# Decoder layer with routed experts: maximum of a weight matrix over partitions by TensorE, projections in halves, pipeline steps re-placed

### Which function is being tuned?

```python
B, S, D, H, E, F = 8, 256, 256, 16, 8, 1024
x = layernorm(x + self_attention(x))            # causal, 16 heads of 16, sigmoid gate on q
x = layernorm(x + cross_attention(x, ctx, mask)) # 16 heads of 16, biases
g = softmax(x @ Wr)                              # 2048 tokens x 8 experts
w, idx = top_k(g, 2); w = w / w.sum(-1)
hid = relu(x @ W1[e]); y[e] = hid @ W2[e]        # W1: 8 x 256 x 1024, W2: 8 x 1024 x 256
out = layernorm(x + sum_k w[k] * y[idx[k]])
```

### Which lines change?

The largest absolute value of a weight matrix is spread over the partitions by a TensorE transpose of the column of 128, a VectorE maximum of the row, and a TensorE matmul with a row of ones, instead of GpSimd's all-reduce. The projections (`features`, `values`, `project_out`) are issued in two halves at two successive steps. `LAG` goes from 5 to 7, and many pieces stand at other steps. On GpSimd the scatter stands behind the low part of the next iteration, one iteration later in program order, and `split_q` ahead of the low part of the first matrix. Cut to its core:

```diff
-LAG = 5
+LAG = 7
 WLAG = 2
 FOUR = 4
-MOVE = 7
-
-
-WEIGHTED = (3, 2)
+MOVE = (8, 7)
+MEASURE = (17, 16)
+HIGH = (0, 2)
+X2_EVAC = 13
+GATES = 15
+TURN = H + LAG - 2
+SPREAD = H + LAG - 1
+
+
+WEIGHTED = (4, 2)
 OUT_T = (5, 5)
 OUT = (7, 7)
-NORM = (9, 10)
-VALUES = (9, 9)
-C_KEYS = 1
-C_KEYS_SPLIT = 5
+NORM = (9, 9)
+VALUES = (8, 10)
+C_KEYS = 3
+C_KEYS_SPLIT = 6
 C_TOKENS_T = 11
 C_QUERIES = 12
-A_QUERIES = 2
+A_QUERIES = 1
 A_KEYS = 4
-X2_T = 12
-LOGITS = 13
-RANKS = 17
+X2_T = 13
+LOGITS = 15
+RANKS = 16
+LOGITS_READ = 14
+C_MASKED = 2
...
-        def largest_of_all(e, m):
-            wait(pool, largest_ready, 2 * e + m + 1)
-            wait(pool, scale_chain, 3 * (2 * e + m))
-            pool.partition_all_reduce(largest_all[:], largest[:], P, PMAX).then_inc(largest_all_ready, 1)
+        def scatter(b):
+            wait(pool, slot_ready, b + 1)
+            for k in range(TOP):
+                for t in range(TT):
+                    pool.indirect_dma_start(R.xs_d, bass.IndirectOffsetOnAxis(ap=slot[:, k, t:t + 1], axis=0),
+                                            C.out[:, t], None).then_inc(scattered, 16)
 
         def low_part(e, m):
             wait(pool, high_ready, 2 * e + m + 1)
...
         def iteration(i, odd):
             if has(i, -1):
                 low_part(i - 1, 1)
+            if has(i, -3):
+                scatter(i - 3)
             if has(i, 0):
                 wait(pool, A.src_in, 16 * (i + 1))
                 wait(pool, A.res_done, i)
                 pool.tensor_copy(A.res[:], A.src[:]).then_inc(A.res_copied, 1)
-                largest_of_all(i, 0)
-                low_part(i, 0)
             if has(i, 1):
                 split_q(A, i + 1)
+            if has(i, 0):
+                low_part(i, 0)
             if has(i, -1):
 
                 wait(pool, A.ln_done, i)
                 wait(pool, C.res_done, i - 1)
                 pool.tensor_tensor(C.res[:], A.out[:], C.bo[:].unsqueeze(1).to_broadcast((P, TT, D)), ALU.add)\
                     .then_inc(C.res_copied, 1)
-            if has(i, 0):
-                largest_of_all(i, 1)
-            if has(i, -2):
-
-                wait(pool, slot_ready, i - 1)
-                for k in range(TOP):
-                    for t in range(TT):
-                        pool.indirect_dma_start(R.xs_d, bass.IndirectOffsetOnAxis(ap=slot[:, k, t:t + 1], axis=0),
-                                                C.out[:, t], None).then_inc(scattered, 16)
 
         schedule(iteration)
+        scatter(B - 1)
...
+        def scale_read(n):
+            pe.wait_ge(scale_chain, 3 * n + 1)
...
-        def features(T, w, rhs, full):
-
-            for m in range(KT):
-                for k in range(KT):
-                    last = pe.matmul(T.pp[:, m * S:(m + 1) * S], w[:, k, m * P:(m + 1) * P], rhs[:, k, :],
-                                     start=(k == 0), stop=(k == KT - 1))
-            last.then_inc(full, 1)
-
-        def values(T, b, before, count):
-            wait(pe, before, count)
-            for t in range(TT):
-                o = T.pp[:, t * D:(t + 1) * D]
-                for k in range(KT):
-                    last = pe.matmul(o, T.cT[:, k, t * P:(t + 1) * P], T.wv[:, k, :],
-                                     start=(k == 0), stop=(k == KT - 1))
-            last.then_inc(T.v_full, 1)
+        def features(T, w, rhs, full, m):
+
+            for k in range(KT):
+                last = pe.matmul(T.pp[:, m * S:(m + 1) * S], w[:, k, m * P:(m + 1) * P], rhs[:, k, :],
+                                 start=(k == 0), stop=(k == KT - 1))
+            if m == KT - 1:
+                last.then_inc(full, 1)
+
+        def values(T, b, t, before, count):
+            if t == 0:
+                wait(pe, before, count)
+                if T.cross and has(b, 1):
+                    scale_read(2 * (b + 1))
+            for k in range(KT):
+                last = pe.matmul(T.pp[:, t * D:(t + 1) * D], T.cT[:, k, t * P:(t + 1) * P], T.wv[:, k, :],
+                                 start=(k == 0), stop=(k == KT - 1))
+            if t == TT - 1:
+                last.then_inc(T.v_full, 1)
...
             wait(pe, pv_evac, 2 * T.order(b) + half + 1)
+            if half == 0 and not T.cross:
+                scale_read(2 * b + 1)
+            if half == 0 and T.cross and has(b, 2):
+                scale_read(2 * (b + 2))
...
-        def project_out(T, b):
+        def project_out(T, b, t):
             wait(pe, T.aT_evac, b + 1)
-            for t in range(TT):
-                for k in range(KT):
-                    last = pe.matmul(T.pp[:, t * D:(t + 1) * D], T.aT[:, k, t * P:(t + 1) * P], T.wo[:, k, :],
-                                     start=(k == 0), stop=(k == KT - 1))
-            last.then_inc(T.o_full, 1)
+            for k in range(KT):
+                last = pe.matmul(T.pp[:, t * D:(t + 1) * D], T.aT[:, k, t * P:(t + 1) * P], T.wo[:, k, :],
+                                 start=(k == 0), stop=(k == KT - 1))
+            if t == TT - 1:
+                last.then_inc(T.o_full, 1)
...
+            if b == 0:
+                scale_read(0)
...
+        def spread_largest(T, n, s, before, count):
+
+            if s == TURN:
+                wait(pe, largest_ready, n + 1)
+                wait(pe, before, count)
+                pe.transpose(T.pp[0:1, 0:P], largest[:], identf[:]).then_inc(largest_turned, 1)
+            if s == SPREAD:
+                wait(pe, biggest_ready, n + 1)
+                pe.matmul(T.pp[:, P:P + 1], ones_row[:], biggest[:], start=True, stop=True).then_inc(biggest_spread, 1)
...
+                if has(i, 0):
+                    if has(i, -1):
+                        spread_largest(C, 2 * i, s, C.q_evac, i)
+                    else:
+                        spread_largest(C, 2 * i, s, C.q_evac, 0)
...
+                if has(i, 0):
+                    if has(i, 1):
+                        spread_largest(A, 2 * i + 1, s, A.k_evac, i + 2)
+                    else:
+                        spread_largest(A, 2 * i + 1, s, A.nm_evac, i + 1)
...
         def high_part(e, m, s):
 
             n = 2 * e + m
-            if s == 0:
+            if s == HIGH[1 - m]:
                 wait(act, scale_ready, n + 1)
                 act.activation(stage[:], stage[:], ACT.Identity, scale=scale[:, 0:1]).then_inc(scaled, 1)
-            if s == 1:
+            if s == HIGH[1 - m] + 1:
...
...
                         copy(C.cT[:], pp3(C), C.kv_full, b, C.kv_evac)
                     high_part(b, 1, s)
                     end(A, b, s)
-                    if s == MOVE:
+                    if s == MOVE[0]:
                         store_matrix(b, 1)
-                    if s == C_KEYS + 1:
+                    if s == C_KEYS + 2:
                         evac_k(C, b)
                     if s == C_TOKENS_T + 1:
                         copy(C.xT[:], pp3(C), C.src_full, b, C.src_evac)
+                    if s == C_QUERIES + 2:
                         high_q(C, b)
-                if has(i, 0) and s == VALUES[0] + 1:
+                if has(i, 0) and s == VALUES[0] + 2:
                     evac_v(A, i)
-                if has(i, 0) and s == MOVE:
+                if has(i, 0) and s == MOVE[0]:
                     load_matrix(i, 0)
...
                 if has(i, 0):
                     high_part(i, 0, s)
-                    if s == MOVE:
+                    if s == MOVE[1]:
                         store_matrix(i, 0)
                         load_matrix(i, 1)
...
-                    if s == X2_T + 1:
+                    if s == X2_EVAC:
-                    if s == LOGITS + 2:
+                    if s == GATES:
...
-        def measure(e, m, s):
+        def measure(e, m, s, T):
 
             n = 2 * e + m
-            if s == H:
+            if s == MEASURE[m]:
                 wait(dve, stage_in, 16 * (n + 1))
-                wait(dve, largest_all_ready, n)
+                wait(dve, largest_turned, n)
                 dve.tensor_reduce(largest[:], stage[:], X, ALU.max, apply_absolute_value=True)\
                    .then_inc(largest_ready, 1)
-            if s == H + LAG - 1:
-                wait(dve, largest_all_ready, n + 1)
+            if s == TURN:
+                wait(dve, largest_turned, n + 1)
+                wait(dve, biggest_spread, n)
+                dve.tensor_reduce(biggest[:], T.pp[0:1, 0:P], X, ALU.max).then_inc(biggest_ready, 1)
+            if s == SPREAD:
+                wait(dve, biggest_spread, n + 1)
                 wait(dve, scaled, n)
                 c = Steps(dve, scale_chain, 3, n)
-                c.link(dve.tensor_scalar(power[:], largest_all[:], LEAST, None, ALU.max))
+                c.link(dve.tensor_scalar(power[:], T.pp[:, P:P + 1], LEAST, None, ALU.max))
...
-            if s == OUT[T.cross]:
+            if s == OUT[T.cross] + 1:
                 residual(T, b)
...
-                    measure(i, 0, s)
+                    measure(i, 0, s, C)
...
```

(56 more changed lines are left out.)

### Where does the old version spend its time?

How to read it: one execution, slowest core, us unless ns; L and a number is a source line. 1 busy time by engine, 2 the same in 40 slices (tenths; PEclk the granted TensorE clock), 3 DMA queues, 4 the chain that set the end, 5 groups by cost and what they waited for, 6 DMA issues and landing times. The chain is left out here.

```text
span 977.7 us, 15474 instructions
## 1 busy us (share of the span) xinstructions
PE 705.5 (72%) x5820; PEld 534.7 (55%) x5820; DVE 553.5 (57%) x1282; ACT 336.3 (34%) x603; POOL 188.5 (19%) x169
## 2 busy tenths in 40 slices
PE   3365487776786776776876856650999999999930
PEld 2243365554454554554554533330898998899830
DVE  7233667676676676676675662625443444344455
ACT  2033145543553553453453543230221222112212
POOL 5031032322321311311312230101000000000272
PEclk8577779998998998998898987785999999999975
DMA  4825975575475565656656433005666666666643
GB/s 134 189 75 94 180 142 123 84 160 139 87 148 131 99 136 136 120 110 149 127 90 146 121 60 72 25 21 185 236 258 226 222 258 247 245 220 252 233 139 127
DMA packets 80482, 145.29 MB, mean 149 GB/s; under 512 B 7928, under 2 KB 67224, under 8 KB 72472
## 3 DMA queue, kind: packets, MB, share of 16 engines
q1 hardware_dynamic: 58280, 96.32, 40.4%
q10 hardware_dynamic: 19056, 39.59, 12.4%
q0 software_dynamic: 3072, 8.39, 2.8%
HBM read 83.31 MB, written 33.30 MB: 119 GB/s over the span
## 5 line engine op out<-in xcount | busy, mean ns | idle before, releaser
L883 ACT ACTIVATE p<-ps 128x384 f32<-128x384 f32 (+1 forms) x256 | 131.1, 542 | 132.9 <-PE ps L655 49.2
L1526 ACT ACTIVATE hid<-ph 128x512 f16<-128x512 f32 x92 | 54.9, 597 | 213.3 <-PE ph L1486 213.3
L1486 PE MATMUL ph<-xTt,w 128*128 128x256 f16 x1104 | 125.8, 274 | 0.0
L1498 PE MATMUL py<-w,hid 128*128 128x256 f16 x1104 | 124.1, 273 | 0.0
L1067 DVE TENSOR_REDUCE cross_mx<-pm 128x2 f32<-128x512 f32 x128 | 84.5, 685 | 58.8 <-PE pm L621 58.7
L1486 PEld LDWEIGHTS ph<-xTt,w 128*128 128x128 f16 x1104 | 108.9, 99 | 13.0
L1498 PEld LDWEIGHTS py<-w,hid 128*128 128x128 f16 x1104 | 108.0, 98 | 12.5
L1070 DVE TENSOR_REDUCE self_mx<-pm 128x3 f32<-128x384 f32 x128 | 67.9, 552 | 65.9 <-PE pm L626 65.1
L1595 DVE SCALAR_TENSOR_TENSOR hid<-ph,hid 128x512 f16<-128x512 f32 x92 | 63.6, 692 | 53.5 <-ACT hid L1526 53.5
L545 POOL TENSOR_TENSOR parts<-stage,parts 128x2048 f16<-128x2048 f32 x16 | 65.0, 4061 | 122.0 <-ACT parts L948 64.7
L625 PE MATMUL pm<-self_ks,self_qs 96*128 96x128 bf16 (+1 forms) x256 | 54.1, 268 | 43.4 <-DMA self_ks<-self_kp 16.3
(11 more groups left out here) (245 smaller groups left out, 1196.5 us busy)
## 6 DMA issues: line engine op xcount, KB each, us to landing
w<-expert_parts SPq DMA_DIRECT2D x46, 1024.0 KB, 6.2
stage<-w ACTq DMA_DIRECT2D x16, 1024.0 KB, 9.3
expert_parts<-parts ACTq DMA_DIRECT2D x16, 1024.0 KB, 5.6
self_qs<-self_qp SPq DMA_DIRECT2D x48, 128.0 KB, 8.2
self_ks<-self_kp SPq DMA_DIRECT2D x48, 128.0 KB, 8.3
cross_ks<-cross_kp SPq DMA_DIRECT2D x48, 128.0 KB, 5.1
cross_qs<-cross_qp SPq DMA_DIRECT2D x48, 128.0 KB, 4.7
xin<-sorted_x SPq DMA_DIRECT2D x23, 256.0 KB, 6.1
```

The source lines that it names most:

```text
L883: act.activation(p[:, h % (2 * FOUR), 0:n], ps[:, h % 2, 0:n], ACT.Exp).then_inc(exp_done, 1)
L1486: last = pe.matmul(o, w1[:, u, a, k, f * P:(f + 1) * P], xT[:, u, b, k], start=(n == k == 0), stop=(n == len(PRODUCTS) - 1 and k == KT - 1))
L1498: last = pe.matmul(py[:, u, t * D:(t + 1) * D], hid[:, u, a, f, t * P:(t + 1) * P], w2[:, u, b, f], start=(f == n == 0), stop=(f == FT - 1 ...
L1526: act.activation(hid[:, u, 0, 2 * f:2 * f + 2], ph[:, f].rearrange("p (f t) -> p f t", f=2), ACT.Relu)\
```

### What were the times without the change?

| | |
|---|---|
| time, median of 3 runs | 983.41 us (980.41 to 990.02) |
| profiled execution: its own time | 979.42 us |
| profiled execution: span | 977.7 us, 15474 instructions |
| TensorE matmul busy | 705.5 us (72%) |
| VectorE busy | 553.5 us (57%) |
| ScalarE busy | 336.3 us (34%) |
| GpSimd busy | 188.5 us (19%) |
| TensorE clock granted, mean | 0.868 of full speed |

### Did it help?

Change in run time: +0.56%.

The changed kernel took 991.05 us (median of 20 runs, 987.45 to 999.35) against 986.07 us of the kernel before in the same runs: ratio 1.0056, 95% interval 1.0038 to 1.0074. It is slower by half a per cent, where 958 us was predicted.

What follows compares the result with a forecast made beforehand. The prediction took one blocked chain in the first half to bound the kernel: GpSimd's late low part holding ScalarE, then TensorE. Sum: 983 - 27 (stall) - 10 (halves) + 12 (lag) = 958 us, range 932 to 985 us.

Steps and rivals of the forecast that it cites:

- After it GpSimd now has only work with slack: First half, GpSimd behind the moved scatter: work there can wait, so the low part ends near 367.7 us and ScalarE hardly stops.
- The 7.1 us: First half, GpSimd: time between the last scatter DMA and the low part, without any traced instruction, read as the scatter's own tail.
- The forecast gain from this stall: First halves: low part ahead of the scatter saves 4.5 us in each of six iterations, about 27 us.
- second bound: First half: VectorE read maxima and statistics during the stall, so not all returns; 4.5 us taken for each iteration.
- Replacing it is worth little: GpSimd's all-reduce: 0.38 us sixteen times, so replacing it gains little; its successor hangs on TensorE's order at a half's end.
- The lag: Drain of each half: LAG 7 adds two steps, about 1 us a half less early-step losses, some 12 us lost.
- The halves: Projections issued in halves: some 10 us saved over the 18 halves, an estimate.
- The strongest way to the other side: The 7 us belong to the low part or next GpSimd work; wait remains, drain and new waits add: 995 us; slower 0.15.

### Why was the prediction wrong?

**The main cause.** The change won some 37 us by freeing GpSimd of a gap of 7 us in the first half and gave all of it back, most of it by one order in the second half: `split_q`, the splitting of q, ahead of the low part of the first matrix. Its parts, put on one after the other and each measured: spread by TensorE 0.9598 of the kernel before; with the scatter behind the low part and LAG 7 0.9574; with the halves 0.969; with the re-placed steps 0.9807; with `split_q` ahead of the low part of the first matrix, which is the whole change, 1.0056. The largest single loss is that last order on GpSimd: some 23 us in the changed kernel (967.92 without it, 991.05 us with it), and 42 us where it was put alone on the kernel with the spread (947.27 against 989.7 us).

**"After it GpSimd now has only work with slack": the step that failed.** "It" is the scatter, behind which the low part no longer stands. The prediction read the first half, where GpSimd held ScalarE, and saw that the change frees it; its sum has no term for the new place of `split_q`. It didn't read the second half, where the change puts `split_q`, 3.7 us of GpSimd (412.60 to 416.31 us), ahead of a 4.06 us low part. The low part had been free to start when ScalarE was done; now it ran 4.4 us later. There it held ScalarE's store 4.92 us, and VectorE's cast of k took 3.75 us instead of 0.48, which TensorE paid with 3.00 us of idle time. In the mean of iterations 3 to 6 first halves went from 40.9 to 35.1 us, second halves from 30.5 to 36.4. Moving only VectorE's split of k behind the low part brought the time to 974.01 us, 17 of the 23 us, so the held cast is most of it as far as that move shows.

**The 7.1 us were not the scatter's tail.** The prediction took the time between the last scatter DMA and the low part for the scatter's own. With the all-reduce gone and the scatter still in front, the low part started 0.27 us behind the last scatter DMA; with the all-reduce kept and the scatter behind, the copy after the scatter started at once. In the kernel before, 6.8 to 7.7 us stand between an all-reduce, or the last scatter DMA behind it, and the next tensor operation of GpSimd. The forecast gain from this stall was right in kind, since either change hides it, but too small: 27 us were forecast, and 35.5 and 37.1 us came from the two changes alone (948.85 and 947.27 against 984.37 us). The first halves fell from 40.9 to 34.6 and 34.2 us, so 6.3 to 6.7 us came back in each and not 4.5: VectorE's work under the stall was no second bound.

**"Replacing it is worth little", said of the all-reduce: wrong.** Its record is 0.38 us; replacing it was worth 37 us. The price of an operation was read from its own record and not from the gap behind it. Rows that told it were in the trace of the kernel before (timeline, GpSimd and ScalarE):

```profile
55.22 0.38 POOL L541 PARTITION_ALL_REDUCE largest_all<-largest  x1 [38.37 <-DVE largest L1219]
...
58.83 1.90 ACT L948 CAST parts<-stage 128x2048 f16<-128x2048 f32 x1
...
63.00 4.05 POOL L545 TENSOR_TENSOR parts<-stage,parts 128x2048 f16<-128x2048 f32 x1 [7.40 <-issue]
```

The first low part starts 7.40 us behind the first all-reduce, though ScalarE's high part had ended at 60.73 us and no scatter stands near.

**The lag had the wrong sign.** Some 12 us of loss were put down to two more drain steps a half. Measured alone, LAG 7 was 1.0% faster: 0.6 us more in each first half, but 2.1 us less in each second half. On the kernel with the spread, with the scatter moved as well, it made no difference (946.3 against 947.27 us). The sum counted the drain at one end of a half alone. Why the second halves win was not tried; their mean granted clock was 0.98 to 1.00, where it was 0.95 before.

**The halves had the wrong sign.** Issuing the projections in halves was to save 10 us. On the kernel with the spread, the scatter moved and LAG 7, the halves cost 13 us (946.3 to 958.96): each reader stands a step later, and ScalarE's wait for the variance, behind the output projection and the residual, grew from 16.3 to 28.6 us. That the later readers and not the halves themselves cost it is argued, not shown. The re-placed steps, for which the sum had no term, cost some 9 us more (958.96 to 967.92). The values of self attention put right behind that chain, at step 8, account for all of that: with them at step 10 the kernel took 955.89 us, 12 us less. Part of these 12 us may be the clock, 0.880 of full speed over the run against 0.863.

**The strongest way to the other side** was named as a gap that stays or moves to the next GpSimd work. That the time came close to it (991 against 995 us) is luck: the gap vanished, and an order on GpSimd took its place. Without that order the kernel took 967.92 us, 10 us from the 958 us forecast, but by errors that cancel: a larger gain from the gap, and a loss by halves and steps instead of one by the lag.

**What stays open.** The parts do not add: `split_q` first costs 42 us without the halves and the new steps, and 23 us with them. The clock differs between stretches of one run: in the changed kernel with the low part first, one first half took 35.1 us at a mean granted clock of 0.91 and another 38.5 us at 0.80, and why was not tried. With `split_q` first on the spread alone the second halves had 0.86 to 0.87, without it 0.88 to 0.95; by the halves without it (31.87 us at 0.88, 30.7 to 31.0 at 0.94 and 0.95) that is about 1 of the 6.5 us that each grew by, an estimate. No version with `split_q` first and no hold on ScalarE nor VectorE was run.

Of the versions run, the spread alone beats both kernels, at 947.27 us; the scatter's move and LAG 7 on top, 946.3 us, are not told apart from it.

### To carry to other kernels

When a change moves work in one engine's fixed order, list every item that now stands behind another one, in every stage, with who waits for it; here the gain in the stage that was looked at was paid in the next. Read an operation's price from the gap up to the next one of its engine, not from its record alone. And put a long GpSimd operation where VectorE has none of the operations to run that the next section shows held.

### What did the runs show of the hardware?

Behind a GpSimd `PARTITION_ALL_REDUCE` of 0.38 us the next tensor operation of GpSimd stands 6.8 to 7.7 us in 15 of 16 places of the kernel before (in the other it waited longer for ScalarE), counted from the last scatter DMA where one lies between; a memset put behind it started at once, and four scatter DMAs in between don't shorten the gap behind them. With no scatter between, it runs out unseen while that operation waits for something else: with the scatter moved behind the low part, 8.54 us behind the all-reduce, the low part started 0.09 us after ScalarE's high part. The Trainium skill, "GPSIMD Engine Reference", section "2.1 Instruction dispatch", says that the first call to a freshly loaded kernel costs some 6 us, with no instruction in the profile. The gap measured here is of that kind and somewhat longer; that it is such a load no run here shows.

While GpSimd's 4 us subtraction runs, some VectorE operations do not finish, and end just behind it. In the kernel before, first half (timeline, GpSimd's low part ran from 370.82 to 374.87 us, and this one ended at 374.89):

```profile
372.59 2.30 DVE L1135 TENSOR_SCALAR self_ve<-self_mv 128x2 f32<-128x2 f32 x1
```

The same operation took 0.17 us in the changed kernel, at 387.00 us, where GpSimd's copy was just ending (387.02). The f32 to bf16 cast of 128x512 took 0.43 us free and 3.75 us held, the subtraction of two tiles 0.69 and 4.43 us. A maximum read from PSUM took its usual 0.69 us under a low part (412.34 us, with the low part from 410.78 to 414.85 us, in the version with the split of k moved), and two batch statistics read from SBUF their usual 0.89 us (371.23 us in the kernel before). The Trainium skill, "SBUF — State Buffer", section "SBUF: two separate sides", says that VectorE and GpSimd share a pair of ports that one of them holds for a whole instruction. The traces agree: the held cast ended at 420.66 us, 0.29 us after GpSimd's operation.
